# Copied dot products through DRAM, and a reordered block loop, in a gated delta recurrence on eight cores

## The chip, the cores and the metric

The kernel runs on the 8 cores of one Trainium2 chip. Each core computes its own 2 of the 16 sequences of the batch; the cores don't exchange data. The metric is the device time in microseconds of the slowest core. On each core five engines work side by side, each with its own queue of instructions: PE (TensorE, matmuls), DVE (VectorE), ACT (ScalarE), POOL (GpSimd) and SP (SyncE), which here only issues transfers. They wait for one another by semaphores.

## The reference, cut to what matters

The program is two layers of attention, cross attention and feed-forward. The change lies in the first attention, a recurrence with a state matrix per head:

```python
q = silu(conv(x @ Wq.T));  k = silu(conv(x @ Wk.T)) * DK ** -0.5;  v = silu(conv(x @ Wv.T))
a = sigmoid(x @ Wa.T + ba);  beta = sigmoid(x @ Wb.T + bb)
def step(S, xs):
    q_t, k_t, v_t, a_t, b_t = xs
    Sk = einsum('bhvk,bhk->bhv', S, k_t)
    S = a_t[..., None] * S - (b_t[..., None] * (Sk - v_t))[..., None] * k_t[:, :, None, :]
    o_t = einsum('bhvk,bhk->bhv', S, q_t)
    return (S, o_t)
# then layer norm over each head, a gate, the output product Wo, added to x
```

Per core there are 2 sequences, 128 tokens, 16 heads of 128; all of it in float32.

## The kernel before, in words

The recurrence isn't run token by token. Each token's update u solves a triangular system whose coefficients are dot products of keys with keys, and the outputs need dot products of queries with keys. The 128 tokens are cut into NB = 4 blocks of BL = 32; a block has STEPS = 8 steps of N = 4 tokens, and a half-block is G = 4 steps. A lane is one head of one sequence, L = 32 lanes. Within a step DVE solves four tokens one after the other from `rows_k`, the key products within the four (`solve`). What earlier tokens of the same block give comes by near matmuls on PE (`near_matmuls`), over distances of 4, 8 and 16 tokens; what earlier blocks give comes by the far matmuls (`far`, and `multiply_old` for blocks before the last one).

**Where the dot products go.** ACT copies them per head into `near` (within a block) and `dots` (token against all later tokens, 96 partitions). SP stores `near` to DRAM, and `gather(k)` brings, with 14 small transfers from DRAM to DRAM for each block, the pairs within four tokens into `pairs_k` and `pairs_q`. `load_pairs(m)` then spreads the rows of half-block m over all partitions, `rows_k` and `rows_q`. `load_near_far(slot, j, k)` (L470) copies the products of block j with block k + 1 from `dots` into `near_far`, from SBUF to SBUF in eight transfers of 32 KB, in pieces of 128 bytes. SP's queue holds all this in one written order: gather 0, rows of half-blocks 0 and 1, far load 0, gather 1, far load 1, gathers 2 and 3, far load 2, rows of half-block 2, and so on.

**One step n of block k.** DVE's `base` lifts the urgent near product (L632) and subtracts it (L638); before the subtraction it waits for a fold named in the list there. `solve` (L648, L650) ends with L665, which gives `aged4` (even n) or `octet` (odd n). ACT keeps a copy, PE turns the result (`turn`, L1298 or L1290), ACT copies it out (L1175 or L1173), PE multiplies: first the urgent product for the next step (L1316 or L1322), then the deferred ones for later tokens. For n = 3 the deferred ones reach sixteen tokens back and hold keys (c = 0) and queries (c = 1): L1331 and L1332, 16 matmul calls' worth in all. DVE reads deferred products one step later, times a decay (`read_deferred`: L678, L684, L686, L691, L692), into `prod4`, `prod8` and `prod16`, and POOL subtracts them from `wanted` (`fold`, L910; the query part of the sixteen tokens at L932). In the free time of a step DVE does `query` products (L702) and spreads the next coefficients (`space4` L587, `space8` L594).

**POOL's list per block**, in order: far folds (`fold_far`), `ripen`, `query_sum`, folds of steps 1 to 3 with `late_tables` and `weights(2k+1)` among them, `query_sum`, `query_weights(2k)`, the fold of step 4, `ripen`, `tables(2k+2)`, two writes of the past (L954), folds of steps 5 and 6, two more writes, `half_tables`, `span(k+1)` (L854), `weights(2k+2)` (L864, needs the `rows_k` of the next half-block), `fold_queries`, `query_weights(2k+1)`, the fold "4@7".

**The turn to the next block.** PE's `far(k)` needs the past written; it runs an `occupy` (a matmul of 512 columns on ones, L152, which keeps the engine busy), turns the block (L1377), and multiplies (L1386). DVE's `read_far` (L610) needs these, `span`, and the fold "4@7" of the block before. Then come the first base (L627) and the solve, which needs `weights`. `turn_old` (L1350) and `multiply_old` (L1363) handle the blocks before the last one, in steps 2 to 4 and 5 to 6. The banks 4 and 5 hold the deferred sixteen-token products and two of the four far products.

## Time and profile before

| | us |
|---|---|
| median of 3 runs | 760.72 |
| lowest and highest | 755.28, 798.51 |
| the profiled execution | 756.99 |
| its span (core 4, the slowest) | 754.8 |
| spans of the other cores | 747.8 to 754.5 |
| first attention: block loop | about 150 to 366 |

The profile is of one execution, on its slowest core. Times in its rows are us from the first instruction. A timeline row gives the start, the length from the first to the last of the merged instructions, the engine, the line and kind, output and input by tile names (buffer numbers left out), the count, and in brackets the idle time before it and what ended that. PE writes a matmul of float32 as two records. The tile g_moe_down holds `wanted` and `prod_far` in this stage, a_past holds `near`, and a_scalars is one half of `prod16`.

### The profile page before, as it was taken

Reading aid. Unit: us, or ns where it says so; the run is one execution under the profiler, and the core shown is the slowest. Engines: PE = TensorE matmul, PEld = TensorE weight load, DVE = VectorE, ACT = ScalarE, POOL = GpSimd, SP = SyncE. Lnnn points to the kernel's source line nnn. Section 1 sums busy time; section 2 is a strip of 40 time slices with the busy share of each in tenths; the row PEclk is TensorE's granted clock in tenths of the full one; section 3 lists DMA queues with packets and bytes.
Section 4 is the critical chain, followed back from the end, with each engine's and each line's share of the span. In section 5 each row is a group of like instructions: output and inputs, shape, how many; then the busy total and the mean of one; then the engine's idle time right before and its main releaser. Section 6 shows DMA issues by size and latency. Waiting matters only on the chain. (4 is left out here: it accounts for less than half of the span.)

```text
span 754.8 us, 10711 instructions; the slowest of 8 cores (747.8 to 754.8 us)
## 1 busy us (share of the span) xinstructions
PE 600.9 (80%) x3520; PEld 425.2 (56%) x3520; DVE 413.5 (55%) x1235; ACT 259.9 (34%) x847; POOL 267.6 (35%) x336
## 2 busy tenths in 40 slices
PE   0999996877036757785559999899899699899997
PEld 0777775544025537553217666568656445577775
DVE  1488887476076586477494598721255556432222
ACT  1466665413024244211251377521134156121110
POOL 0144445667158868776455019100100300000000
PEclk9999998898656656658789999989999799999999
DMA  4364550141112022016001960088000000000000
GB/s 116 107 157 155 161 157 16 57 106 16 36 56 70 1 71 70 2 56 206 1 0 21 132 177 1 1 294 293 15 12 1 0 1 1 0 1 1 0 1 14
DMA packets 31728, 48.75 MB, mean 65 GB/s; under 512 B 19717, under 2 KB 25367, under 8 KB 30616
## 3 DMA queue, kind: packets, MB, share of 16 engines
q1 hardware_dynamic: 29338, 45.97, 22.0%
q10 hardware_dynamic: 2336, 2.11, 1.2%
q8 instruction: 28, 0.46, 0.3%
q14 instruction: 26, 0.21, 0.1%
HBM read 45.17 MB, written 1.39 MB: 62 GB/s over the span
## 5 line engine op out<-in xcount | busy, mean ns | idle before, releaser
L152 PE MATMUL bank<-g_ones 128*128 128x512 f32 x142 | 84.8, 722 | 7.5 <-PEq L98 7.1
L1264 PE MATMUL bank<-a_xnT,a_wbuf 128*128 128x256 f32 x320 | 74.2, 389 | 0.0
L531 DVE SCALAR_TENSOR_TENSOR a_acc<-bank,a_scalars,a_acc 128x254 f32<-128x254 f32 (+2 forms) x144 | 59.9, 468 | 17.4 <-ACT a_acc L1035 17.4
L1264 PEld LDWEIGHTS bank<-a_xnT,a_wbuf 128*128 128x128 f32 x320 | 61.2, 195 | 9.3 <-issue 0.8
L1150 ACT COPY a_kept_u<-bank 128x128 f32<-128x128 f32 x32 | 8.5, 265 | 117.0 <-DVE a_aged L665 76.3
L152 PEld LDWEIGHTS bank<-g_ones 128*128 128x128 f32 x142 | 29.0, 228 | 32.0 <-issue 28.6
L2285 DVE TENSOR_TENSOR e_hidden<-e_gated,bank 128x256 f32<-128x256 f32 x28 | 11.8, 422 | 61.6 <-PE bank L2347 61.5
L776 POOL TENSOR_TENSOR a_q<-a_acc,a_sig 128x256 f32<-128x256 f32 x16 | 15.5, 966 | 75.5 <-ACT a_sig L1076 75.5
L1298 PE MATMUL bank<-g_ident,a_aged 128*128 128x128 f32 x16 | 6.4, 402 | 40.9 <-DVE a_aged L665 40.9
L1035 ACT ACTIVATE a_acc<-bank,a_scalars 128x256 f32<-128x256 f32 x48 | 23.7, 561 | 39.9 <-POOL a_kb L782 35.4
L1723 ACT ACTIVATE w_moe_up<-w_moe_up,c_low 128x256 f32<-128x256 f32 x64 | 32.0, 500 | 12.7 <-DVE c_low L1612 12.7
L2301 ACT ACTIVATE e_gated<-bank 128x256 f32<-128x256 f32 x28 | 10.8, 384 | 71.0 <-PE bank L2339 68.8
L610 DVE TENSOR_TENSOR g_moe_down<-bank,a_from_block 128x256 f32<-128x256 f32 x24 | 13.0, 613 | 38.3 <-POOL g_moe_down L910 38.3
L910 POOL TENSOR_TENSOR g_moe_down<-g_moe_down,a_prod 128x128 f32<-128x128 f32 (+2 forms) x36 | 24.2, 671 | 26.4 <-DVE a_prod L691 16.3
L2353 PE MATMUL bank<-g_moe_down,e_hidden 128*128 128x256 f32 x112 | 31.4, 404 | 0.5 <-DVE e_hidden L2285 0.5
L1298 PEld LDWEIGHTS bank<-g_ident,a_aged 128*128 128x128 f32 x16 | 2.7, 169 | 49.5 <-DVE a_aged L665 48.7
L2029 ACT ACTIVATE c_probs<-c_probs,c_low 128x128 f32<-128x128 f32 x64 | 24.8, 389 | 14.1 <-DVE c_low L1948 14.0
L2339 PE MATMUL bank<-e_xnT,w_moe_gate 128*128 128x256 f32 x112 | 28.8, 380 | 0.0
L2339 PE MATMUL bank<-e_xnT,w_moe_up 128*128 128x256 f32 x112 | 28.8, 379 | 0.0
L754 DVE RECIPROCAL g_moe_down<-g_moe_down 128x512 f32<-128x512 f32 x8 | 26.5, 3329 | 1.5 <-ACT g_moe_down L1234 1.5
L2280 DVE TENSOR_TENSOR m_hidden<-m_gated,bank 128x256 f32<-128x256 f32 x16 | 6.7, 421 | 37.2 <-ACT m_gated L2301 37.2
L1290 PE MATMUL bank<-g_ident,a_octet 128*128 128x128 f32 x32 | 9.1, 378 | 21.7 <-DVE a_octet L665 21.7
(342 smaller groups left out, 1546.4 us busy)
## 6 DMA issues: line engine op xcount, KB each, us to landing
a_wbuf<-in_a_w SPq DMA_DIRECT2D x16, 640.0 KB, 4.2
a_rows_q<-pairs_q SPq DMA_DIRECT2D x8, 640.0 KB, 4.2
w_moe_gate<-in_e_wg SPq DMA_DIRECT2D x1, 3584.0 KB, 14.4
w_moe_up<-in_e_wu SPq DMA_DIRECT2D x1, 3584.0 KB, 25.2
g_moe_down<-in_e_wd SPq DMA_DIRECT2D x1, 3584.0 KB, 35.8
a_codes<-in_m_codes SPq DMA_DIRECT2D x16, 192.0 KB, 3.5
w_moe_gate<-in_m_scales SPq DMA_DIRECT2D x24, 128.0 KB, 10.2
a_rows_k<-pairs_k SPq DMA_DIRECT2D x7, 384.0 KB, 4.0
```

The lines of the kernel that those rows point to most:

```text
L152: pe.matmul(bank[:, :], g.ones[:, :], bcast(g.ones[:, :], 1, BANK // P), start=True, stop=True)
L531: ins = dve.scalar_tensor_tensor(o, raw_of(h, c)[:, :, 0:T - lag], scalar(h, 4 * c + j), o, ALU.mult, ALU.add)
L610: prodded.rise(dve.tensor_tensor(prod_far[:, c, :, lanes], p_far[j][:, :, c].rearrange("p l x -> p x l"), from_block[:, c:c + BL, lanes], ...
L754: inverted.rise(dve.reciprocal(root[i % 2], root[i % 2]))
L776: pool.tensor_tensor(q_h[p][:, :, :], acc[p][:, 0], sig[p][:, 0], ALU.mult)
L910: folded.rise(pool.tensor_tensor(to, to, by, ALU.subtract))
L1035: return act.activation(acc[p][:, c], raw_of(h, c), ACT.Identity, bias=scalar(h, 12 + c), scale=scalar(h, 4 * c + 3))
L1264: ins = pe.matmul(o, w[:, c, i * P:(i + 1) * P], xnT[:, c, :], start=(c == 0), stop=(c == KT - 1))
L1723: ins = act.activation(probs[:, step % 3, h], probs[:, step % 3, h], ACT.Exp, bias=low[:, step % 3, h:h + 1], scale=-1.0, accum_out=sums[: ...
L2029: ins = act.activation(probs[:, step % 3, i], probs[:, step % 3, i], ACT.Exp, bias=low[:, step % 3, i:i + 1], scale=-1.0, accum_out=sums[: ...
L2339: ins = pe.matmul(p_gu[t % 3][:, o:o + N_TOK], w[:, c, t * P:(t + 1) * P], xnT[:, c, :], start=(c == 0), stop=(c == KT - 1))
L2353: ins = pe.matmul(p_acc[b][:, 0:D], hidden[:, t % 3, b * T:(b + 1) * T], wd[:, t, :], start=(t == 0), stop=(t == tiles - 1))
```

## The change

1. The copied products `dots` get another order (head modulo 4 first). After gather 0 and the first rows, four transfers store them to DRAM (`store_dots`, 96 rows of 6 KB each). A far load then is one transfer of 256 KB from DRAM in pieces of 128 bytes, instead of eight from SBUF. There are four stores and six loads. SP waits for the stores behind gather 1, and issues the three first far loads there, ahead of gathers 2 and 3.
2. `read_far` no longer waits for the fold "4@7" of the block before, only for an older far fold.
3. The key fold over sixteen tokens becomes two, "16ka" of four tokens and "16kb" of eight; only the first is needed by step 5.
4. The query products over sixteen tokens leave step 3: PE computes them after the near matmuls of step 4 (`late_matmuls`), DVE reads them in step 5 (`read_late`), POOL folds them after the fold of step 5 (`fold_late`). The start of the second half of the query accumulation moves from step 4 to step 5.
5. Since the far products share their banks, all eight old multiplies run after step 6, and two old copies of ACT move to step 5. In steps 1 and 2 of blocks 1 and 2 PE gets an `occupy` it didn't have.
6. POOL: `query_weights(2k)` moves behind the fold of step 4, all four writes of the past behind the folds of step 6. DVE: two query products move from step 0 to step 1 and two from step 1 to step 3; the spacing of `space8` moves to the end of the block before.

```diff
-        dots = s.sb("dots", [P, 2, H, 2, FAR])
+        dots = s.sb("dots", [P, 4, 8, 2, FAR])
...
+        dots_dram = nc.dram_tensor("dots_rows", [NB - 1, 4, BL, 16, FAR], F32, kind="Internal").ap()
...
-            mine = [(1, "8_1a"), (2, "8_1b"), (3, "8_2"), (3, "4_2"), (4, "4_3")] if k else []
-            following = [(4, "4_0"), (5, "8_0a"), (5, "4_1"), (7, "8_0b")] if k + 1 < NB else []
+            mine = [(2, "8_1b"), (3, "8_2"), (3, "4_2"), (4, "4_3")] if k else []
+            following = [(4, "4_0"), (5, "4_1"), (7, "8_0"), (7, "8_1a")] if k + 1 < NB else []
...
-        TURN_OLD, MULTIPLY_OLD = {2: (0,), 3: (1,), 4: (2, 3)}, {5: range(4), 6: range(4, 8)}
+        TURN_OLD, MULTIPLY_OLD = {2: (0,), 3: (1,), 4: (2, 3)}, {6: range(8)}
...
+                def store_dots():
+
+                    for i in range(4):
+                        dots_stored.rise(sp.dma_start(dots_dram[:, i].rearrange("j t g x -> j t (g x)"), dots[0:FAR, i].rearrange("p g c t -> p (g c t)")))
+
                 def load_near_far(slot, j, k):
 
-                    for i in range(4):
-                        for c in range(2):
-                            source = dots[j * BL:(j + 1) * BL, :, i::4, c, k * BL:(k + 1) * BL].rearrange("p b q x -> p (b q) x")
-                            near_far_loaded[slot].rise(sp.dma_start(near_far[i * BL:(i + 1) * BL, slot, :, c], source))
+                    source = dots_dram[j].rearrange("i t g x -> (i t) g x")[:, :, k * BL:(k + 1) * BL]
+                    near_far_loaded[slot].rise(sp.dma_start(near_far[:, slot].rearrange("p g c x -> p (g c) x"), source))
...
+                store_dots()
+                gather(1)
+                dots_stored.wait(sp, 4)
                 load_near_far(0, 0, 0)
-                gather(1)
                 load_near_far(1, 0, 1)
+                load_near_far(2, 1, 2)
                 for k in range(2, NB):
                     gather(k)
-                load_near_far(2, 1, 2)
...
-                        folded.wait(dve, folded_by(k - 1, "4@7"))
+                        q_started.wait(dve, 2 * (k - 1))
+                        if k > 1:
+                            folded.wait(dve, folded_by(k - 1, "far_k47"))
...
-                    name = {1: "far_k1" if k else None, 2: "far_k23" if k else None, 3: "8k@2", 4: "far_k47" if k else None, 5: "16k", 6: "16k", 7: "8k@6"}[n]
+                    name = {1: "far_k1" if k else None, 2: "far_k23" if k else None, 3: "8k@2", 4: "far_k47" if k else None, 5: "16ka", 6: "16kb", 7: "8k@6"}[n]
...
+                def read_late(k):
+
+                    late_made.wait(dve, k + 1)
+                    if k > 0:
+                        folded.wait(dve, folded_by(k - 1, "16q"))
+                    for b in range(2):
+                        prodded.rise(dve.tensor_tensor(prod16[b], p_defer16[b][:, 1], from_half[:, 1:CH + 1, lanes_of(b)], ALU.mult))
...
-                        if k > 0 and n in (0, 1):
-                            query(2 * k - 1, (2 * n, 2 * n + 1))
-                        if k > 0 and n in (1, 2):
-                            space8(k, 1, slice(n - 1, n))
+                        if k > 0 and n in (1, 3):
+                            query(2 * k - 1, (n - 1, n))
+                        if k > 0 and n == 2:
+                            space8(k, 1, slice(1, 2))
...
-                            space8(k + 1, 0, slice(0, 1))
...
-                        space8(k + 1, 0, slice(1, 2))
+                        space8(k + 1, 0)
+                        space8(k + 1, 1, slice(0, 1))
...
+                    if n == 5:
+                        q_started.wait(pool, 2 * k)
                     if n == 4:
-                        q_started.wait(pool, 2 * k)
-                        fold(k, "16k", wanted[:, 0, x + N:x + CH], prod8[:, :], "16k1")
-                        prodded.wait(pool, read_by(k, "16q1"))
...
+                        fold(k, "16ka", wanted[:, 0, x + N:x + 2 * N], prod8[:, 0:N], "16k1")
+                        fold(k, "16kb", wanted[:, 0, x + 2 * N:x + CH], prod8[:, N:], "16k1")
...
-                    query_weights(2 * k)
                     fold_near(k, 4)
                     ripen(k, 4)
+                    query_weights(2 * k)
                     if far:
                         ripened.wait(pool, 4 * k + 3)
                         tables(2 * k + 2)
-                        fresh.wait(pool, STEPS * k + 4)
+                    fold_near(k, 5)
+                    fold_late(k)
+                    fold_keys(k, 6)
+                    if far:
+                        fresh.wait(pool, STEPS * k + 7)
                         for e in range(2):
                             write_past(k, octet[:, e], from_half[:, CH], 8 * e)
-                    fold_near(k, 5)
-                    fold_keys(k, 6)
...
-                        if k > 0 and n in (1, 4):
-                            start_query(k, n // 3)
+                        if k > 0 and n in (1, 5):
+                            start_query(k, n // 5)
...
-                            for c, lo in ((0, N), (1, 0)):
-                                o = p_defer16[b][:, c, lo:]
-                                pe.matmul(o, uT16[:, b], spaced8[0][:, b, c, 8 + lo:], start=True, stop=False)
-                                ins = pe.matmul(o, uT8[:, b], spaced8[1][:, b, c, lo:], start=False, stop=True)
+                            ins = defer16(b, 0, N)
...
+                        if n == 4:
+                            prodded.wait(pe, read_by(k, "16k1"))
+                            late_matmuls()
...
-                        else:
+                        if not old or n in (0,1,2):
                             occupy(pe, g, p_turn, 1)
```

## Rows read from the trace of the kernel before

**Rows 1.** Windows of core 4: time, busy us (x) by engine, PEclk, DMA share, GB/s

```profile
210.00:262.00 52.00, 35.52 (x228) 27.15 (x228) 34.32 (x108) 19.17 (x69) 41.42 (x59) 0.61 0.16 46
```

**Rows 2.** Waits, 140 to 350 us: waiting engine and line, releaser, total, times, longest

```profile
DVE g_moe_down L610 <- POOL g_moe_down L910: 38.3, 3, 25.8
...
DVE bank L638 <- POOL g_moe_down L910: 2.4, 3, 1.1
```

**Rows 3.** Timeline of SP's queue: start, us, line, transfer, how many

```profile
155.04 6.09 SPq L474 DMA_DIRECT2D a_near_far<-a_dots  x8
...
176.30 3.98 SPq L459 DMA_DIRECT2D pairs_k<-near_rows  x6
...
195.70 5.25 SPq L474 DMA_DIRECT2D a_near_far<-a_dots  x8
...
201.06 0.53 SPq L482 DMA_DIRECT2D a_rows_k<-pairs_k  x1
```

**Rows 4.** Timeline of POOL at the end of block 0

```profile
184.46 1.26 POOL L854 TENSOR_TENSOR a_from_block<-a_from_block,a_from_half 128x512 f32<-128x512 f32 x1 [0.23 <-POOL a_from_half L811]
...
204.94 0.85 POOL L864 TENSOR_TENSOR a_rows_k<-a_rows_k,a_decay 128x256 f32<-128x256 f32 x1 [19.22 <-DMA a_rows_k<-pairs_k]
```

**Rows 5.** Timeline of DVE at the start of block 1

```profile
209.75 2.16 DVE L610 TENSOR_TENSOR g_moe_down<-bank,a_from_block 128x256 f32<-128x256 f32 x4 [25.84 <-POOL g_moe_down L910]
...
212.44 0.25 DVE L648 TENSOR_TENSOR a_step_prod<-a_rows_k,bank 128x96 f32<-128x96 f32 x1
```

**Rows 6.** Timeline of POOL in the second half of block 1

```profile
236.41 1.14 POOL L875 TENSOR_TENSOR a_rows_q<-a_rows_q,a_ends 128x256 f32<-128x256 f32 x2
...
239.47 1.27 POOL L910 TENSOR_TENSOR g_moe_down<-g_moe_down,a_prod 128x384 f32<-128x384 f32 x1 [1.92 <-ACT g_moe_down L1166]
...
256.39 1.26 POOL L854 TENSOR_TENSOR a_from_block<-a_from_block,a_from_half 128x512 f32<-128x512 f32 x1 [0.22 <-issue]
...
261.75 0.45 POOL L910 TENSOR_TENSOR g_moe_down<-g_moe_down,a_prod 128x128 f32<-128x128 f32 x1
```

**Rows 7.** Timeline of DVE, blocks 1 and 2

```profile
225.12 0.29 DVE L665 TENSOR_TENSOR a_aged<-bank,a_ends 128x128 f32<-128x128 f32 x1
...
227.26 0.30 DVE L632 TENSOR_TENSOR bank<-bank,a_starts 128x128 f32<-128x128 f32 x1 [0.32 <-PE bank L1316]
...
235.24 0.29 DVE L665 TENSOR_TENSOR a_aged<-bank,a_ends 128x128 f32<-128x128 f32 x1
...
237.93 0.62 DVE L684 TENSOR_TENSOR a_prod<-bank,a_from_half 128x192 f32<-128x192 f32 x2 [2.40 <-PE bank L1332]
...
240.77 0.29 DVE L638 TENSOR_TENSOR bank<-g_moe_down,bank 128x128 f32<-128x128 f32 x1 [0.68 <-POOL g_moe_down L910]
...
242.73 0.29 DVE L665 TENSOR_TENSOR a_octet<-bank,a_ends 128x128 f32<-128x128 f32 x1
...
245.26 0.30 DVE L632 TENSOR_TENSOR bank<-bank,a_from_mid 128x128 f32<-128x128 f32 x1 [0.31 <-PE bank L1322]
...
262.43 2.16 DVE L610 TENSOR_TENSOR g_moe_down<-bank,a_from_block 128x256 f32<-128x256 f32 x4 [6.58 <-POOL g_moe_down L910]
...
269.05 1.14 DVE L702 TENSOR_TENSOR a_rows_q<-a_rows_q,a_kept_u 128x512 f32<-128x512 f32 x2
...
304.43 0.30 DVE L632 TENSOR_TENSOR bank<-bank,a_starts 128x128 f32<-128x128 f32 x1 [2.72 <-PE bank L1316]
```

**Rows 8.** Timeline of PE, second half of blocks 1 and 2

```profile
246.90 1.99 PE L1363 MATMUL bank<-a_near_far,g_moe_down 32*128 32x64 f32 x32
...
252.77 2.08 PE L152 MATMUL bank<-g_ones 128*128 128x512 f32 x2
...
256.48 2.42 PE L1386 MATMUL bank<-a_near_far,a_pastT 32*128 32x64 f32 x64
...
304.68 3.69 PE L1363 MATMUL bank<-a_near_far,g_moe_down 32*128 32x64 f32 x64
```

**Rows 9.** DMA issues: tile, count, KB each, median us to landing

```profile
a_dots<-in_a_wo SPq DMA_DIRECT2D x1, 2048.0 KB, 11.2
```

More of the change, by code:

```diff
@@ L346, in layer0_attention @@
         near_far_loaded = [counts(f"near_far_loaded{i}", by=16) for i in range(NB - 1)]
+        dots_stored, late_made = counts("dots_stored", by=16), counts("late_made")
         halved, copied_half = counts("halved"), counts("copied_half")
@@ L679, in read_deferred @@
                     elif n == 4:
-                        if k > 0:
-                            folded.wait(dve, folded_by(k - 1, "16q"))
                         folded.wait(dve, folded_by(k, "8q@2"))
@@ L684, in read_deferred @@
                             prodded.rise(dve.tensor_tensor(prod8[:, :, lanes_of(b)], p_defer16[b][:, 0, N:CH], after[:, N:CH, lanes_of(b)], ALU.mult))
-                        for b in range(2):
-                            prodded.rise(dve.tensor_tensor(prod16[b], p_defer16[b][:, 1], after[:, 1:CH + 1, lanes_of(b)], ALU.mult))
                     else:
-                        last = (k, "16k") if n == 6 else (k - 1, "8q@6")
+                        last = (k, "16kb") if n == 6 else (k - 1, "8q@6")
                         if last[0] >= 0:
@@ L925, in fold_near @@
                         q_started.wait(pool, 2 * k - 1)
+                    if n == 5:
+                        q_started.wait(pool, 2 * k)
                     if n == 4:
[L927 to L933 removed]
+                        fold(k, "16ka", wanted[:, 0, x + N:x + 2 * N], prod8[:, 0:N], "16k1")
+                        fold(k, "16kb", wanted[:, 0, x + 2 * N:x + CH], prod8[:, N:], "16k1")
                     elif n % 2:
@@ L938, in fold_near, with fold_late @@
                         fold_queries(k, n)
+                def fold_late(k):
+                    q_started.wait(pool, 2 * k)
+                    prodded.wait(pool, read_by(k, "16q1"))
+                    folded.wait(pool, folded_by(k, "16q") - 1)
+                    for b in range(2):
+                        to = wanted[:, 1, CH:, lanes_of(b)]
+                        ins = pool.tensor_tensor(to, to, prod16[b], ALU.subtract)
+                    folded.rise(ins)
                 def fold_keys(k, n):
@@ L1060, in copy_dots @@
                         act.copy(near_halves[:, :, :, b, :, h], blocks.rearrange("p c (q i) -> p c q i", q=BL // 8)[:, :, :, 0:N])
[L1061 removed]
+                        dots_out[b].rise(act.copy(dots[0:FAR, h % 4, b * 4 + h // 4, :, :], p_dots[b][0:FAR, BANK // 2:BANK // 2 + 2 * FAR].rearrange("p (c t) -> p c t", c=2)))
                 pack(0)
@@ L1200, in _ @@
                             age_past(k, n)
-                        if old and n in (3, 4):
-                            for i in (2 * n - 6, 2 * n - 5):
+                        if old and n in (3, 5):
+                            for i in (n - 3, n - 2):
                                 copy_old(k, i)
@@ L1302, in turn, with defer16, late_matmuls @@
                     turned.rise(ins)
+                def defer16(b, c, lo):
+                    o = p_defer16[b][:, c, lo:]
+                    pe.matmul(o, uT16[:, b], spaced8[0][:, b, c, 8 + lo:], start=True, stop=False)
+                    return pe.matmul(o, uT8[:, b], spaced8[1][:, b, c, lo:], start=False, stop=True)
+                def late_matmuls():
+                    for b in range(2):
+                        ins = defer16(b, 1, 0)
+                    late_made.rise(ins)
                 def near_matmuls(k, n):
@@ L1355, in multiply_old @@
                     past_out.wait(pe, 4 * k)
-                    near_far_loaded[1].wait(pe, 8 * k)
+                    near_far_loaded[1].wait(pe, k)
                     if k > 1:
-                        near_far_loaded[2].wait(pe, 8)
+                        near_far_loaded[2].wait(pe, 1)
                     for j in range(k):
@@ L1379, in far @@
                             block_turned.rise(ins)
-                    near_far_loaded[0].wait(pe, 8 * (k + 1))
+                    near_far_loaded[0].wait(pe, k + 1)
                     first_turned_out.wait(pe, k + 1)
```

17 lines of the change are left out of this document (5 added, 12 removed).

## The prediction

> **What bounds the kernel now.** I read the table by stretches first. In the second block of the stage that the diff touches, POOL is the fullest engine (41.42 of 52 us), PE and DVE follow at 35, and the granted clock is 0.61, so nearer to the lower of its two levels, 1.2 GHz [rows 1]. No engine is full: a chain bounds this stage. The waits say where it is held: DVE's reads of the far products wait for a POOL fold three times, 38.3 us in all, 25.8 of it once [rows 2].
>
> The queue of SP explains the long one. It issues one transfer after the other: the eight pieces of a far load take 6.09 us the first time, 5.25 later, and two gathers of 14 transfers 19.4 us (176.30 to 195.70), 0.69 each. Only at 201.06 does it come to the key rows of half-block 2 [rows 3]. POOL had ended `span` at 185.7, waits 19.2 us for them and starts at 204.94, 3.9 us after their issue [rows 4]; it needs some 1.25 for them (0.85 and a product of half the size), and then still folds and weights queries for 3.4 us, ahead of and with the fold that DVE waits for. DVE reads the far products at 209.75 and solves at 212.44 [rows 5].
>
> At the later turns nothing is late by DMA. POOL works from the sixteen-token fold (239.47) to the end of `span` (257.65) with one gap of 0.2, and another 4.5 us until the fold "4@7" ends at 262.2 [rows 6]. DVE starts at 262.43 [rows 7], so solves at 265.1; the third turn repeats it.
>
> **Part 1, the transfers.** Between 155.04 and 201.06 SP issues 24 far transfers and three gathers. After: four stores, three gathers, three loads; 24 transfers become seven. From 155.04: four stores, bounded by the 0.53 of the key rows' issue and 0.76 of a first far piece [rows 3], I take 0.45 as these are whole rows: 1.8. A gather, 9.7. Three loads, 0.65 each (5.25/8), 2.0. Two gathers, 19.4. Key rows are issued at 187.9 instead of 201.1. The stores bring 96 partitions x 6 KB x 4 = 2.4 MB; the 2 MB of output weights landed in 11.2 us [rows 9], so they land at about 155 + 13 = 168, and SP's wait for them, which stands behind the gather that ends at 166.5, costs 0 to 3; I take 1. Issue at about 188.7, arrival 3.9 later, POOL's two products 1.25: solve at 193.8. Next bound: POOL's own chain, 2.5 longer after the change (below), ends `span` at 188.2 and with the far read lets the solve start at 190.9, so only 2.9 more is to be had here. Gain of the first turn 212.44 - 193.8 = **18.6**.
>
> The unknown price is a load of 2048 pieces of 128 bytes from DRAM. From below 0.65 us of SP (priced as an instruction, since a gather's transfer with under 100 pieces costs as much as a far piece with 256); from above 5.25 (priced by the piece, eight times 256). I take the lower, and keep both.
>
> Eight old transfers, 2048 pieces of 128 bytes from SBUF to SBUF, pass in 5.25 us [rows 3]. The Trainium skill, "DMA: Bandwidth & Descriptors", section "Why small descriptors are slow (HBM only)", says that small pieces are slow only where HBM is an end of the transfer, and this change makes it one; by that rule the loads land later than their SBUF form did, which changes the sum only if they also hold up what is behind them, rival (b). No row of before has such a load.
>
> **Part 2, the fold wait.** DVE's first far read then needs `span`, the far matmuls and an old fold, not "4@7". Query work on POOL (3.4 us) and that fold then run beside the far read (2.2) and the solve. They push POOL's far folds: 4.7 us after `span` they may begin, far_k1 is done 5.5 after, and DVE wants it about 7 after; hidden. POOL then reaches its next wait for DVE, where it idled 3.4 us, some 1.5 late; hidden too.
>
> **Part 3, block stage, per turn (k=1).** Step 0: the two query products (1.14 [rows 7]) leave the place where DVE, not PE, sets the next base: gain 1.0. They now stand in steps 1 and 3, where the turn-copy-matmul wait has room. Step 4: today DVE ends the solve at 235.53, waits for the deferred matmuls until 237.93, reads 1.7 us of products, then waits for the 384-wide fold; the subtraction runs at 240.77 [rows 7]. With half the matmuls gone, no q_started wait and a 128-wide fold first, it follows after the bare PE round (225.41 to 227.26, 1.85 us) plus 0.4: 237.8. Gain 3.0 [rows 7]. Step 5: eight more matmuls (2.8 at the low clock) and two old transposes stand ahead of the turn: loss 1.0. Step 6: old multiplies no longer delay the turn: 0.7 here, 2.4 in the third turn, whose step-7 base waited 2.72 [rows 7]. An added 512-wide `occupy` in steps 1 and 2: loss 0.3, and about 0.5 back from the higher clock in step 3.
>
> Turn, by POOL: from first sixteen fold to end of `span` it takes 18.2 now [rows 6]; add the moved query weights (2.3) and 0.17 for the split: 20.6. Turn, by PE: all old multiplies come after step 6, 1.99 more for k=1, 3.69 more for k=2, then occupy and transposes 3.7 (252.77 to 256.48), far matmuls 2.4 [rows 8], perhaps 2.0 at a higher clock. Relative to the end of solve 4 (235.53), the next solve starts now at +29.6. After: POOL reaches it at 0.75 + 20.6 + 2.7 = +24.0. PE: a base follows its solve after 1.85, or 2.24 where an octet is turned (243.02 to 245.26), and a step takes 2.75 from base to the end of its solve, so with the loss of 1 base 7 comes at 12.4; last near matmul 12.6, multiplies 4.0, then 3.7 + 2.4 = 22.7, far read and copy 2.5: +25.2. PE bounds, gain 4.4; with 1.2 of steps 0 to 3, **5.6**. For k=2 the multiplies take 7.4 and step 5 loses 1.4: +29.0 against +30.1, gain 1.1 + 1.2 = **2.3**, up to 5 if the long run of multiplies raises the clock. DVE's tail, three query products and 2.6 us of spacing, ends some 4 us before either. Last block: step 0 1.0, step 4 1.0 (its fold wait was the longest of L638, 1.1 [rows 2]): **2.0**.
>
> Everything after the stage is unchanged and moves with it. Nothing else is removed; the copy of the dot products on ACT keeps its size.
>
> **Sum.** 18.6 + 5.6 + 2.3 + 2.0 = 28.5. The profiled execution took 757.0 (span 754.8 and 2.2 around it); it lies between the lower and the middle of the three runs (755.28, 760.72). 757.0 - 28.5 = 728.5, so **728**, with its own range 722 to 736: the lower end takes POOL as the bound of the first turn (2.9 more) and the third turn's other 2.7, the upper 5 us of held issue and 3 lost in the steps.
>
> **Rivals.** (a) *Loads priced by the piece.* Three loads cost SP 5.25 each, key rows are issued at 188.7 + 13.8 = 202.5, solve at 207.6: the first turn gains only 4.8, result 742. For it: far pieces cost more than plain loads. Against: gathers with fewer pieces cost the same. 0.13.
> (b) *Loads from DRAM hold the queue (the other side).* If each load keeps what is issued behind it from starting for over 10.2 us (28.5/3 + 0.65), the key rows come so late that all is given back; at 12 us each: 728 + 3 x 11.35 = 762. For it: nothing in these rows has 2048 pieces; against: 2048 pieces in eight transfers passed in 5.25. 0.04.
> (c) *Turns don't shorten.* PE's later multiplies, occupies and late matmuls eat the turns; only the first turn gains: 757.0 - 18.6 = 738.4. For it: PE bounds my sum over POOL by 1 us in one turn and some 5 in the next. 0.14.
> (d) *No change.* SP's queue is not what held the key rows, but the gathers' own landing. Then 757 less the 4 to 6 of the fold wait, 752. Against: issue to POOL's start is 3.9 us [rows 3, 4], as for a load that starts at once. 0.04.
> Forecast 0.65.
>
> **Chances.** A measurement of this kernel tells about 2% from no change, 742 on the profiled time. Forecast, (c) and half of (a) lie below: faster 0.85; rest of (a) and (d): same 0.11; (b): slower 0.04. Range 718 to 742: it takes in (c) and (a) at its edge.
>
> **What would show it.** SP's queue: key rows issued at 187 to 191; loads of 0.65 each. DVE's first far read with its wait on POOL's `span` or on POOL's key-row product, solve near 194. At later turns a wait on PE's far matmuls (L1386 of before), 46 to 47 us between the solves in place of 52.7, then 50. The wait of L684 on PE gone. Wrong: a far load of several us in SP's queue, a late landing, a new DVE wait for `late_made`, or a turn held by POOL's writes of the past.

## The result: about half a per cent, with the first turn later than before

| | before | after |
|---|---|---|
| median of 20 runs, us | 760.13 | 754.24 |
| lowest of them | 755.28 | 751.36 |
| ratio of after to before, 95% interval | | 0.9944 [0.9925, 0.9962] |
| the profiled execution | 756.99 | 753.53 |
| its span | 754.8 (core 4) | 751.6 (core 3) |

The time is outside the range of 718 to 742, and inside the 2% that counts as no change. In some executions some of the cores run at a visibly lower granted clock and take longer; the ratios leave these executions out, and where few others were left I compare the spans of single cores of one chip above a stated clock.

First SP's queue of the changed kernel, from the first key rows to those of half-block 2, to set against [rows 3].

```profile
151.63 0.43 SPq L487 DMA_DIRECT2D a_rows_k<-pairs_k  x1
...
152.57 11.41 SPq L474 DMA_DIRECT2D dots_rows<-a_dots  x4
164.03 13.31 SPq L461 DMA_DIRECT2D pairs_k<-near_rows  x6
177.38 8.90 SPq L461 DMA_DIRECT2D pairs_q<-near_rows  x8
189.33 3.87 SPq L479 DMA_DIRECT2D a_near_far<-dots_rows  x3
193.24 4.84 SPq L461 DMA_DIRECT2D pairs_k<-near_rows  x6
198.12 5.25 SPq L461 DMA_DIRECT2D pairs_q<-near_rows  x8
203.42 3.93 SPq L461 DMA_DIRECT2D pairs_k<-near_rows  x6
207.38 5.25 SPq L461 DMA_DIRECT2D pairs_q<-near_rows  x8
212.75 0.48 SPq L487 DMA_DIRECT2D a_rows_k<-pairs_k  x1
```

Four stores take SP 11.41 us, gather 1 behind them 22.2 us (164.03 to 186.28) where gathers 2 and 3 take 10.1 and 9.2, and the three loads 3.87. From the first key rows' issue to those of half-block 2 it is 61.1 us. Before it was 47.0 (its first key rows were issued at 154.09, the others at 201.06 [rows 3]); I had forecast 188.7 - 154.1 = 34.6.

The four stores don't share the 11.41 us evenly. Here are single issues of the same queue: line, transfer, count, shortest, median and longest in ns, and when the first and the last started.

```profile
L474 SPq DMA_DIRECT2D dots_rows<-a_dots x4: 667/744/9130, 152.6 to 154.9; - x4
...
L461 SPq DMA_DIRECT2D pairs_k<-near_rows x1: 7340/7340/7340, 164.0 to 164.0; - x1
...
L479 SPq DMA_DIRECT2D a_near_far<-dots_rows x3: 608/1276/1899, 189.3 to 191.3; - x3
```

Three stores are issued in 0.67 to 0.77 us each, and the fourth takes 9.13. The first transfer of gather 1 takes 7.34, its thirteen others 0.7 to 1.4. On the other seven cores these two take 8.7 to 9.1 and 7.0 to 7.3. So an issue isn't dear by itself: single issues are held.

The table by stretches of the changed kernel says what the DMA engines did meanwhile. Columns: window and length, busy us (x instructions) of PE, PEld, DVE, ACT and POOL, PEclk, mean busy share of the 16 DMA engines, GB/s.

```profile
156.00:160.00 4.00, 3.49 (x10) 1.88 (x9) 2.61 (x9) 0.87 (x3) 3.08 (x5) 0.63 0.54 209
160.00:164.00 4.00, 2.70 (x19) 2.57 (x20) 1.95 (x9) 0.64 (x2) 0.45 (x1) 1.00 0.20 83
164.00:177.00 13.00, 9.82 (x43) 5.68 (x42) 9.49 (x35) 3.69 (x10) 9.96 (x17) 1.00 0.20 81
177.00:186.00 9.00, 2.61 (x9) 1.43 (x8) 6.63 (x14) 3.37 (x10) 8.46 (x13) 0.64 0.20 81
```

Once the rows of the first half-blocks have landed, the share stands at 0.20 and the rate at 81 GB/s for 26 us on end. A share that stays this even is not a queue of small work; it reads as a fixed few of the engines at full load: 3 of 16 is 0.19. The single packets of this trace say the same: at each of seven instants from 162 to 187 us exactly three are in flight, and the last of 6 KB ends at 188.90. The store's DRAM side has the dimensions 3 x 32 x 1536, its SBUF side 96 rows.

By the Trainium skill, "DMA: Bandwidth & Descriptors", section "Why a DMA increments its semaphore by 16 and not by 1", a transfer is spread over the largest number of engines, up to 16, that divides the size of the outermost dimension of both its sides. For 3 and 96 that is 3, and the share in these rows agrees.

What followed on the engines, in the timelines of POOL, of PE and of DVE (start, us, engine, line, operation, count, and in brackets the idle time before it and what ended it), against [rows 4] and [rows 5]:

```profile
186.39 1.25 POOL L869 TENSOR_TENSOR a_from_block<-a_from_block,a_from_half 128x512 f32<-128x512 f32 x1 [0.23 <-POOL a_from_half L826]
216.69 0.85 POOL L879 TENSOR_TENSOR a_rows_k<-a_rows_k,a_decay 128x256 f32<-128x256 f32 x1 [29.05 <-DMA a_rows_k<-pairs_k]
...
193.37 3.69 PE L1416 MATMUL bank<-a_near_far,a_pastT 32*128 32x64 f32 x64 [9.31 <-DMA a_near_far<-dots_rows]
...
197.17 2.18 DVE L619 TENSOR_TENSOR g_moe_down<-bank,a_from_block 128x256 f32<-128x256 f32 x4 [11.86 <-PE bank L1416]
...
217.98 0.26 DVE L657 TENSOR_TENSOR a_step_prod<-a_rows_k,bank 128x96 f32<-128x96 f32 x1 [18.20 <-POOL a_rows_k L881]
```

POOL waits 29.05 us for the key rows instead of 19.22. DVE's wait for the fold is gone from the far read, which now runs 12.6 us sooner; but it then waits 18.20 us at the solve, for POOL's product of the same key rows. PE too is held once, 9.31 us, since the first far load lands only at 193.4. The solve starts at 217.98 instead of 212.44. This core's queue began 2.46 us earlier than that of before (151.63 against 154.09), so the first turn lost 8.0 us, where 18.6 were to be gained.

The later turns, from DVE's timeline of the changed kernel:

```profile
240.47 0.29 DVE L674 TENSOR_TENSOR a_aged<-bank,a_ends 128x128 f32<-128x128 f32 x1
240.67 0.61 DVE L699 TENSOR_TENSOR a_prod<-bank,a_from_half 128x192 f32<-128x192 f32 x2
...
242.84 0.30 DVE L647 TENSOR_TENSOR bank<-g_moe_down,bank 128x128 f32<-128x128 f32 x1
...
253.58 0.29 DVE L647 TENSOR_TENSOR bank<-g_moe_down,bank 128x128 f32<-128x128 f32 x1 [2.26 <-POOL g_moe_down L925]
...
263.94 2.20 DVE L619 TENSOR_TENSOR g_moe_down<-bank,a_from_block 128x256 f32<-128x256 f32 x4 [3.77 <-PE bank L1416]
...
267.02 0.26 DVE L657 TENSOR_TENSOR a_step_prod<-a_rows_k,bank 128x96 f32<-128x96 f32 x1
...
314.19 2.20 DVE L619 TENSOR_TENSOR g_moe_down<-bank,a_from_block 128x256 f32<-128x256 f32 x4 [5.65 <-PE bank L1416]
...
316.99 0.25 DVE L657 TENSOR_TENSOR a_step_prod<-a_rows_k,bank 128x96 f32<-128x96 f32 x1 [0.16 <-DVE bank L636]
...
352.06 0.29 DVE L674 TENSOR_TENSOR a_octet<-bank,a_ends 128x128 f32<-128x128 f32 x1
```

| stretch, us | before | after | gain | forecast |
|---|---|---|---|---|
| first solve of block 1 to that of block 2 | 52.7 | 49.0 | 3.6 | 5.6 |
| block 2 to block 3 | 52.7 | 50.0 | 2.7 | 2.3 |
| block 3 to the end of its last solve | 38.4 | 35.4 | 3.0 | 2.0 |

In the trace of before these solves start at 212.44, 265.12 and 317.77, and the last one ends at 356.14. The loop gained 9.3 us for a forecast of 9.9. The books close: 9.3 gained, 8.0 lost, and 2.5 from this core's earlier start make 3.8; the profiled executions differ by 3.5. These are one core of each kernel. As medians over all eight cores of the two executions the three stretches are 52.9, 52.6 and 39.0 us before and 48.2, 49.4 and 35.4 after, gains of 4.7, 3.3 and 3.7.

### The profile page after: what moved, and what is told of

It reads as the page before. It is cut to its first block and busy times, and to the rows that moved or that the text cites. A ratio compares the mean times of both kernels' runs of the same rounds, so it can differ in the third digit from the quotient of the medians.

```text
span 751.6 us, 10700 instructions; the slowest of 8 cores (744.3 to 751.6 us)
## 1 busy us (share of the span) xinstructions
PE 601.4 (80%) x3528; PEld 421.4 (56%) x3528; DVE 418.3 (56%) x1232; ACT 259.9 (35%) x847; POOL 268.2 (36%) x340
## 3 DMA queue, kind: packets, MB, share of 16 engines
q1 hardware_dynamic: 29062, 48.32, 22.6%
q10 hardware_dynamic: 2336, 2.11, 2.0%
HBM read 46.74 MB, written 3.75 MB: 67 GB/s over the span
## 5 line engine op out<-in xcount | busy, mean ns | idle before, releaser
L152 PE MATMUL bank<-g_ones 128*128 128x512 f32 x150 | 92.4, 739 | 7.5 <-PEq L98 7.1
L152 PEld LDWEIGHTS bank<-g_ones 128*128 128x128 f32 x150 | 31.3, 232 | 33.0 <-issue 29.5
L1756 ACT ACTIVATE w_moe_up<-w_moe_up,c_low 128x256 f32<-128x256 f32 x64 | 32.0, 500 | 13.2 <-DVE c_low L1645 13.2
L657 DVE TENSOR_TENSOR a_step_prod<-a_rows_k,bank 128x96 f32<-128x96 f32 (+2 forms) x96 | 21.2, 221 | 23.7 <-POOL a_rows_k L881 18.2
L925 POOL TENSOR_TENSOR g_moe_down<-g_moe_down,a_prod 128x128 f32<-128x128 f32 (+1 forms) x40 | 25.1, 627 | 23.5 <-DVE a_prod L704 9.6
L1654 DVE COPY c_probsT<-bank 128x512 f32<-128x512 f32 x32 | 22.1, 690 | 6.3 <-PE bank L1811 5.5
```

The lines of the kernel that those rows point to most:

```text
L152: pe.matmul(bank[:, :], g.ones[:, :], bcast(g.ones[:, :], 1, BANK // P), start=True, stop=True)
L657: chain.did(dve.tensor_tensor(step_prod[:, i:], rows_k[:, m % 2, gr, at:at + left], bcast(p_u[:, i], 1, left), ALU.mult))
L925: folded.rise(pool.tensor_tensor(to, to, by, ALU.subtract))
L1654: dve.tensor_copy(probsT[:, u % 2], p_turned[u % 2][:, :].rearrange("p (h c t) -> p h c t", h=2, c=2))\
L1756: ins = act.activation(probs[:, step % 3, h], probs[:, step % 3, h], ACT.Exp, bias=low[:, step % 3, h:h + 1], scale=-1.0, accum_out=sums[: ...
```

## The experiments

Times are of the slowest core; ratios are to the kernel before, run on the same chip. Two theories stood against each other at first. **S**: the stores run on 3 DMA engines because of their outermost dimension; they drain for 37 us and hold SP's queue. **V** (volume): it is the way through DRAM as such (3.75 MB written to DRAM by the page of the changed kernel, 2.4 more than before; loads in pieces of 128 bytes), whatever the shape of the stores.

**1. Stores by block.** The same bytes to the same addresses, in three transfers with an outermost dimension of 32 in place of four with one of 3:

```diff
-for i in range(4):
-    dots_stored.rise(sp.dma_start(dots_dram[:, i].rearrange("j t g x -> j t (g x)"), dots[0:FAR, i].rearrange("p g c t -> p (g c t)")))
+for j in range(NB - 1):
+    dots_stored.rise(sp.dma_start(dots_dram[j].rearrange("i t g x -> t i (g x)"), dots[j * BL:(j + 1) * BL].rearrange("p i g c t -> p i (g c t)")))
```

> The kernel after, with the dot products stored in three transfers, one per block of 32 tokens (DRAM side 32 rows x 4 x 6 KB), instead of four whose DRAM side is 3 blocks x 32 rows x 6 KB. Same bytes, same 6 KB pieces, same place in the queue. Theory S (spread): the four stores ran on 3 of the 16 DMA engines, since their outermost dimension is 3; in the trace of after the DMA share is 0.20 at 80 GB/s from 164 to 186 us, and 3/16 is 0.19. Then the three stores take 8 to 10 us in all, gather 1 is issued at 0.7 us per transfer again, the key rows of half-block 2 are issued some 22 us earlier (at about 190 instead of 212.8), and the time falls to about 731 us (726 to 737). Rival V (volume): a store of 2.4 MB to DRAM takes this long whatever its shape; the queue looks as in after and the time stays at 753.

Measured at first: 741.5 us, in the one execution not left out, where 726 to 737 was expected; the stores were issued in 1.6 us, where 8 to 10 was expected. It ran again on another chip:

> The kernel of the run e1 again, for its time. Its trace has shown the three stores issued in 1.6 us where after has 11.4, and 41 us from the first key rows to the key rows of half-block 2 where after has 61.1, before 47.0 and e3 46.5. So it should take about 20 us less than after and 5 to 6 less than e3: a ratio of 0.965 to 0.97 to before. If the stores' later drain costs other loads more than the trace showed, it is slower than e3.

Measured: 737.6 us (737.4 to 738.2) against 760.65, ratio **0.9699 [0.9682, 0.9715]**. SP's queue of that run (core 7), and two stretches of its table:

```profile
152.68 0.43 SPq L487 DMA_DIRECT2D a_rows_k<-pairs_k  x1
...
153.62 3.23 SPq L474 DMA_DIRECT2D dots_rows<-a_dots  x3
156.90 6.43 SPq L461 DMA_DIRECT2D pairs_k<-near_rows  x6
163.37 9.13 SPq L461 DMA_DIRECT2D pairs_q<-near_rows  x8
172.54 3.53 SPq L479 DMA_DIRECT2D a_near_far<-dots_rows  x3
...
195.70 0.49 SPq L487 DMA_DIRECT2D a_rows_k<-pairs_k  x1
```

```profile
157.00:163.00 6.00, 4.28 (x15) 2.52 (x15) 3.62 (x13) 1.48 (x5) 3.57 (x6) 0.74 0.96 334
163.00:172.00 9.00, 7.35 (x36) 5.12 (x37) 6.54 (x25) 2.29 (x7) 4.52 (x7) 1.00 0.56 144
```

The DMA share is now 0.96 at 334 GB/s instead of 0.20 at 81, the stores have landed 12.1 us after their issue (median of its three), and the key rows follow the first ones after 43.0 us instead of 61.1 (40.3 to 43.4 on the eight cores, against 60.5 to 61.1). One edit that changes neither bytes nor addresses takes the ratio from 0.9944 to 0.9699, some 18 us, as much as the key rows come sooner: S is shown.

Yet 43.0 isn't 34.6. While 2.4 MB drain, now at a share of 0.96, the gather behind them is still held: 15.6 us instead of the forecast 9.7. The stores cost 3.23 instead of 1.8, the loads 3.53 instead of 2.0. These make 8.9, less the 1.0 that I had for SP's wait, which here is nothing: nearly all of the 8.4 between 43.0 and 34.6.

**2. Four stores, merged rows.** To exclude that the number of the stores mattered, the DRAM buffer gets the order [4][96][...], so that each of four stores has 96 rows on both sides; a far load becomes four transfers.

```diff
-dots_dram = nc.dram_tensor("dots_rows", [NB - 1, 4, BL, 16, FAR], F32)
+dots_dram = nc.dram_tensor("dots_rows", [4, FAR, 16, FAR], F32)
```

> The kernel after with the four stores kept, each of 96 rows of 6 KB, but the DRAM tensor laid out so that blocks and tokens are one dimension of 96 instead of 3 x 32; a far load is then four transfers of 32 partitions instead of one. Number, bytes and row length of the stores are those of after, only the outermost dimension differs. Theory S: the stores are as fast as in e1, and the time is e1 plus 2 to 5 us of SP for nine more first far transfers, about 735 us (730 to 740). If e1 was fast for another reason (three transfers, or rows taken block by block), this one stays at about 753.

Measured: 741.7 us, in the one execution not left out, above the 730 to 740 expected. The stores in SP's queue of core 2, and a stretch of its table:

```profile
159.72 2.41 SPq L474 DMA_DIRECT2D dots_rows<-a_dots  x4
```

```profile
163.00:172.00 9.00, 6.49 (x26) 4.88 (x26) 5.82 (x23) 1.54 (x5) 3.54 (x6) 0.72 1.00 369
```

The share is 1.00 at 369 GB/s. The four stores are issued in 2.1 to 4.6 us, depending on the core, and the key rows follow the first after 41.4 to 44.9. By cores at a clock of 0.86 or more the median span is 732.0 (38 cores), where the cores of before have 752.2 on this chip (35). Four stores of the same size and target memory as in the changed kernel, with 96 in place of 3, behave as three: the dimension is the cause, not the count.

**3. The transfers alone.** Kernel before, with the order of `dots`, the stores, the loads and the queue order of the changed kernel, and nothing of the loop.

> The kernel before with only the transfers of the change: the new order of the copied dot products, four stores, one transfer per far load, and the new order of SP's queue. Block loop as before. If the loss of after at the first turn is the stores' (theory S or V), the key rows come 14 us later than before and the time is about 769 us (765 to 774). If the loss came from the reordered block loop, it is at or below 757.

Measured: the 22 cores at a clock of 0.86 or more had a median span of 765.4, those of before on that chip 752.2: 13.2 us slower. The key rows follow the first ones after 60.5 to 62.2 us, against 46.6 to 47.3 before: 14 later, as expected. (The ratio of run times, 1.049 [1.042, 1.057], holds cores at a lower clock too, so I don't use it.) The waits between 140 and 350 us of its slowest core: waiting engine, line, releaser, total, times, longest.

```profile
DVE g_moe_down L617 <- POOL g_moe_down L917: 49.4, 3, 36.8
POOL a_rows_k L871 <- DMA a_rows_k<-pairs_k: 30.2, 1, 30.2
```

Against [rows 2] the longest wait of DVE has grown from 25.8 to 36.8: the transfers by themselves make the kernel slower, as here nothing takes the old fold wait away.

**4. The loop alone.** The changed kernel with the SBUF-to-SBUF far loads and the queue order of before.

> The kernel after with the transfers of before: eight transfers from SBUF per far load, no stores, SP's queue in the order of before. The block loop, its folds and waits are those of after. Theory (the parts are independent): key rows at about 201 as before, the first turn gains about 6 us by the fold wait that is gone, the later blocks their 9.3 as in after, so about 742 us (738 to 746). Rival: the reordered loop gains only because the start of block 1 was late; then 750 or more.

Measured: 739.5 and 740.5 us, ratio **0.9696 [0.966, 0.9733]**. POOL's and DVE's rows at the first turn:

```profile
201.67 0.85 POOL L873 TENSOR_TENSOR a_rows_k<-a_rows_k,a_decay 128x256 f32<-128x256 f32 x1 [14.43 <-DMA a_rows_k<-pairs_k]
...
202.96 0.25 DVE L651 TENSOR_TENSOR a_step_prod<-a_rows_k,bank 128x96 f32<-128x96 f32 x1 [12.91 <-POOL a_rows_k L875]
```

Without any transfer changed, the loop gives 3%, some 23 us, and the transfers of the change take some 19 of them back (0.9944). With the stores mended, the way through DRAM brings little. Its ratio of 0.9699, on another chip, is the same within intervals of some 3 us. On this chip, by cores at a clock of 0.885 or more, the median span is 732.1 for the loop alone (26 cores), 729.5 for merged rows (26) and 727.2 for stores by block (12). Key rows follow the first after 46.5 us here, nearly as before, and after 43.0 with stores by block. So of the 12.4 us that fewer instructions of SP were to bring (47.0 to 34.6), the ground of my largest term, some 4 come; the rest is paid back as held issue.

**5a and 5b. One transfer moved.** If the key rows' place in the queue is what the first turn hangs on, they can be issued as soon as they are complete, since gather 1 brings them. It is taken from its old place and put behind far load 1, with the waits that it needs; kernel 5a does this to the loop alone (experiment 4), kernel 5b to the kernel before:

```diff
 load_near_far(1, 0, 1)
+grouped[1].wait(sp, 2 * (2 * N - 1))
+fresh.wait(sp, G)
+k_loaded[0].rise(sp.dma_start(rows_k[:, 0], pairs_k[2 * G:3 * G].partition_broadcast(P)))
 for k in range(2, NB):
     gather(k)
```

> The kernel of the run e3 (block loop of after, transfers of before) with one transfer moved: the key rows of half-block 2 are issued right behind far load 1, ahead of gathers 2 and 3 and far load 2, instead of behind them. Theory Q (the wait at the first turn is nothing but the place of the key rows in SP's queue): in e3 DVE stands 12.9 us at the first solve of block 1 while POOL waits 14.4 us for the rows; both waits go, the bound becomes POOL's span and the far matmuls, and the time is 12 to 13 us below e3's, so about 728 us on a chip where e3 takes 740. Rival: gathers 2 and 3 or the rows' own landing hold it, and the time stays within 3 us of e3's.

> The kernel before with the same single transfer moved: key rows of half-block 2 right behind far load 1. Nothing of the change is in it. Theory Q: POOL ends span at 185.7 in the trace of before, its key products and the folds up to 4@7 follow without a wait, DVE reads the far products at about 190.5 instead of 209.75: 19 us less, a ratio of about 0.975. That would be over four times what the whole change gave. Rival: as in e5, the ratio stays above 0.995.

Measured: 5a 728.45 us (726.5 to 729.9), ratio **0.9575 [0.955, 0.960]**; 5b 742.9 us (742.0 to 743.8), ratio **0.977 [0.9748, 0.9793]**. First SP and DVE in 5a:

```profile
175.33 0.51 SPq L498 DMA_DIRECT2D a_rows_k<-pairs_k  x1
...
190.03 2.19 DVE L616 TENSOR_TENSOR g_moe_down<-bank,a_from_block 128x256 f32<-128x256 f32 x4 [4.61 <-PE bank L1413]
```

then DVE in 5b:

```profile
190.62 2.16 DVE L613 TENSOR_TENSOR g_moe_down<-bank,a_from_block 128x256 f32<-128x256 f32 x4 [6.59 <-POOL g_moe_down L913]
```

In 5a the key rows of half-block 2 follow the first ones, issued at 152.69, after 22.6 us; before it was 47.0. The solve no longer waits at all: the far read is held by PE's far matmuls. In 5b the first far read waits 6.59 us for the fold, just as the second turn does in [rows 7] (6.58), where it was 25.84. One small transfer in another place gives 17.8 us, three times the 5.9 of the whole change, and 5a is faster than both kernels.

**6. The fold wait put back**, in kernel 5a:

```diff
-if k > 1:
-    folded.wait(dve, folded_by(k - 1, "far_k47"))
+folded.wait(dve, folded_by(k - 1, "4@7"))
```

> e5 with one wait put back: DVE's first far read waits again for the fold 4@7 of the block before. In the trace of e5 that fold ends at 192.96 and the read starts at 190.03, so each of the three turns should get up to 3 us longer if the read is what the next solve waits for: 7 to 9 us in all, a ratio of about 0.968 against 0.9575 of e5. Rival: the solve is held by POOL's later work anyway, then within 2 us of e5.

Its ratio of 0.998 [0.992, 1.003] holds cores at a lower clock and tells nothing of the edit. Kernel 5a didn't run on this chip; the nearest that did is that of experiment 7 below. By cores at a clock of 0.885 or more, the 24 of this kernel have a median span of 730.8 and the 24 of experiment 7 one of 723.2: 7.6 us for three waits. The stretches from one block's first solve to the next, from block 0 on, allow the comparison with 5a itself. As medians over the eight cores they are 49.9, 51.5 and 52.1 us here, 46.8, 47.3 and 48.9 in kernel 5a, and 48.4, 47.6 and 49.5 in experiment 7: 10.5 us against the one, 8.1 against the other. The waits show it in kind:

```profile
DVE g_moe_down L615 <- POOL g_moe_down L921: 21.9, 3, 7.7
```

So part 2 of the prediction is right in kind, and the fold wait is worth some 8 to 10 us once the key rows come early; the size rests on these comparisons of cores.

**7. The fold of step 6 ahead of the late folds, in kernel 5a.** The new wait at 253.58 comes from POOL's order. Here POOL does the key fold first.

> e5 with POOL's fold of step 6's keys (0.45 us) ahead of the two late sixteen-token query folds (1.46 us) instead of behind them. DVE waits 2.5, 2.35 and 2.0 us for that key fold at step 7 of blocks 0 to 2 in e5, a wait that the kernel before has not. If the turn hangs on DVE's last step, each turn gets 1.5 us shorter, 4 us in all (0.952). If it hangs on POOL's tables, as the far matmuls' wait for ACT's copy behind them says, the time moves by less than 2 us.

Measured: 728.4 and 736.5 us, ratio 0.9615 [0.9525, 0.9706], which holds the 0.9575 of kernel 5a. DVE's wait for the key fold falls from 2.5 us to at most 1.0, yet the three stretches add up to 145.5 us against 143.0 in kernel 5a. No gain: the turn doesn't hang on DVE's last step.

**8. The spacing of 1536 columns in two halves**, in kernel 5a. In the changed kernel a POOL instruction of 128 columns, next to this DVE instruction (1.75 us; its row also holds one of 512 columns), took 2.11 us, where the same line takes 0.58 in the other turns:

```profile
257.50 2.11 POOL L844 TENSOR_TENSOR a_starts<-a_starts,a_decay 128x128 f32<-128x128 f32 x1
...
257.50 2.67 DVE L601 TENSOR_TENSOR a_spaced<-a_near,a_mask 128x1536 f32<-128x1536 f32 x2
```

> e5 with DVE's spacing at the end of a block, one instruction of 1536 columns (space8 of octet 0 for both sequences), split into two of 768. In the traces of after and e3, one POOL table instruction of 128 columns that starts beside the long spacing takes 2.05 to 2.11 us instead of 0.46 to 0.52, in each of the three turns. Theory L (POOL's instruction waits until the DVE instruction beside it is over): with halves it takes at most 1.3 us, and each turn that POOL or the copy behind it bounds becomes up to 0.8 us shorter, 1 to 2 us in all. Rival: the stretch is by the total amount of DVE work; the POOL instructions together take as long, and the time does not move.

Measured: 730.3 us, ratio 0.9597 [0.9574, 0.962], so no gain over kernel 5a, where 1 to 2 us were expected. The rows of this kernel, POOL and DVE:

```profile
231.20 0.58 POOL L842 TENSOR_TENSOR a_starts<-a_starts,a_decay 128x128 f32<-128x128 f32 x1
231.85 1.25 POOL L824 TENSOR_TENSOR a_from_half<-a_starts 128x128 f32<-128x128 f32 x1
233.18 1.91 POOL L824 TENSOR_TENSOR a_from_half<-a_from_half,a_starts 128x128 f32<-128x128 f32 x2
...
231.85 2.94 DVE L598 TENSOR_TENSOR a_spaced<-a_near,a_mask 128x768 f32<-128x768 f32 x3
```

The single stretch of 2.11 became 1.25 and a stretched pair (1.91 for two, 0.98 for the same pair in the changed kernel, which has no such neighbour there). POOL is held while DVE runs its wide instruction, however that is cut.

**9. Occupies.** In kernel 5a, once without those added in steps 1 and 2, once without the one of the later turns:

```diff
-if not old or n in (0,1,2):
+if not old or n == 0:
```

```diff
-occupy(pe, g, p_turn, 1)
+if k == 0:
+    occupy(pe, g, p_turn, 1)
```

> e5 without the matmuls of 512 columns that the change adds in steps 1 and 2 of blocks 1 and 2 (the step-0 one stays). If they keep the granted clock up for the near matmuls behind them and cost little, the kernel gets slower by 1 to 2 us; if they only stand in the way of the next turn, it gets faster by up to 1 us. My forecast was that they about cancel: within 1 us of e5.

> e5 without the matmul of 512 columns that PE runs between the old multiplies and the transposes at the turns after blocks 1 and 2 (1.87 us from its start to the transposes). In the turn after block 2 PE is the bound (multiplies 6.4 us, no gap up to the far matmuls), so 1.9 us less there if the clock holds; after block 1 PE waits for ACT anyway, so nothing. Expected 1 to 2 us less than e5; if the granted clock falls without it, the far matmuls take longer and it is 0 to 1 us slower.

Measured: 732.8 and 724.9 us, one execution each. Their cores at a clock of 0.885 or more have medians of 720.0 and 720.8, against 723.2 of experiment 7 on that chip. But experiment 7 is slower in the block loop than 5a, from which these two kernels are made: the three stretches and the last block add up to 178.5 and 180.5 us here, 177.8 in kernel 5a and 181.0 in experiment 7. So nothing here speaks for less filling, and a difference of 4 us also lies between the chips (the cores of before have a median of 754.9 on one and 750.7 on the other). Neither is settled.

## Why the prediction was wrong, and where it held

**The step that failed** is the price of the stores in part 1: "four stores, bounded by the 0.53 of the key rows' issue and 0.76 of a first far piece [rows 3], I take 0.45 as these are whole rows: 1.8", and "they land at about 155 + 13 = 168". The last of their packets ended at 188.9, and they cost SP 11.4 us and gather 1 behind them another 12.5. The price of one issue was not the fault: three of the four took 0.67 to 0.77. What I had put at nothing in the sum, and at 5 us in the range, is that issues are held while the stores drain, 9.1 us at the fourth store and 7.3 at the gather's first transfer. I bounded the landing by 2 MB in 11.2 us [rows 9], which is 187 GB/s where the stores had 81, and never set the store's two access patterns beside each other. Term by term, in us of SP's queue:

| term | forecast | after | stores by block (1) |
|---|---|---|---|
| stores | 1.8 | 11.4 | 3.2 |
| gather 1 | 9.7 | 22.2 | 15.6 |
| wait for the stores | 1.0 | 3.0 | 0 |
| three loads | 2.0 | 3.9 | 3.5 |
| gathers 2 and 3 | 19.4 | 19.5 | 19.6 |

The excess of after is 26 us, and the solve came 26.6 later than forecast once the core's earlier start is added (217.98 + 2.46 against 193.8). The miss of the whole time, 754.2 - 728, is 26 too. Of the queue's excess 18.1 us go with the stores' shape (61.1 to 43.0). The rest of the sum held: the loop gained 9.3 for 9.9, though this is close in part by luck, as its three parts missed by -2.0, +0.4 and +1.0.

A second weakness stays with the mended stores, the other 8.4: I took a gather's cost as SP's alone. It depends on what is still draining ahead of it. With that, even stores at a share of 0.96 would have given a first turn of some 10 us, not 18.6: a time of about 736, at the upper edge of my own range for the likeliest case. Measured were 737.6.

**The rivals.** (a), loads priced by the piece: 5.25 each was its price. The three in a row took 0.61, 1.28 and 1.90, the three later ones, with nothing large in flight, 0.52 to 0.57. My 0.65 was right for a load by itself; what comes on top is held issue again. (b), loads that hold the queue, had the right picture, a transfer from or to DRAM that holds what stands behind it, at the wrong transfer: not a load but the stores. The Trainium skill's rule that I weighed, that small pieces are slow only where HBM is an end of the transfer ("DMA: Bandwidth & Descriptors", "Why small descriptors are slow (HBM only)"), changed nothing in the time. The loads landed 5.4 us after their issue (median), an eighth of one from SBUF after 2.0; no run loads 256 KB from SBUF in one transfer, so the rule itself isn't tested. Behind the three loads one issue of the gather took 1.5 us, the others 0.6. (c), turns that don't shorten, is out by the table above. (d), gathers held by their own landing, is out by 5a and 5b: with the queue order alone the wait of 25.84 falls to 6.59, and in 5a no wait for key rows is left at that turn.

**What bounds the kernel** was read rightly: SP's queue, and in it the key rows of half-block 2. Kernel 5b shows it, with 17.8 us for this transfer alone. My first-turn gain of 18.6 was nearly reached that way, without `dots` going through DRAM.

**The fold wait** is gone from DVE's far reads, as the change says, and by experiment 6 it is worth some 8 to 10 us in the three turns once the key rows come early. **Step 4** came out as forecast: base 2.1 us after the solve's end (240.76 to 242.84) instead of 5.2 [rows 7], a gain of 3.1 for 3.0, with the wait on the deferred matmuls gone. **Steps 0 to 3** of block 1, from its first solve to the end of solve 4, took 22.8 us instead of 23.1, a gain of 0.3 for my 1.2. **The turn** took 26.3 us from the end of solve 4 to the next solve for my 25.2. DVE's far read waits for PE, as forecast, but by two things that I had not: PE's transposes waited for ACT's copy, and its far matmuls took 3.12 us at a granted clock of 0.61, not 2.0 to 2.4 (before: 2.42 at 0.80). ACT in turn had waited for the POOL instruction that experiment 8 is about. PE's rows and ACT's:

```profile
256.52 1.52 PE L1407 MATMUL bank<-g_ident,a_past 128*128 128x128 f32 x6
260.35 0.44 PE L1407 MATMUL bank<-g_ident,a_past 128*128 128x128 f32 x2 [2.30 <-ACT a_pastT L1241]
260.72 3.12 PE L1416 MATMUL bank<-a_near_far,a_pastT 32*128 32x64 f32 x64
...
259.73 0.30 ACT L1123 COPY a_from_half<-a_starts 128x128 f32<-128x128 f32 x1 [2.95 <-POOL a_starts L844]
```

That chain from DVE's spacing over POOL and ACT to PE costs little: in experiment 8, where PE waits at most 1.0 us at this place, the stretch from block 1 to block 2 is 47.0 us for 47.3 in kernel 5a, and the next one 49.3 for 48.9 (medians over the eight cores).

**Step 7's wait** of 2.26 us for the key fold was not in my list; I had cleared POOL's later work by its total and not by the order in which DVE needs its pieces. By experiment 7 it costs nothing at the turn.

What stays open: by which mechanism draining stores hold SP's issue, and why at the fourth store and the gather's first transfer. The rows show that they do, and that with the store's shape mended the longest held issue falls from 9.13 us to 2.4 (2.3 to 2.6 over the cores). The occupies are open too.

## What to carry to other kernels

Before pricing a transfer, write down both its access patterns and look at the outermost dimension of each; an even DMA share near k/16 in the table by stretches, here 0.20 for 3/16, is the sign that only k engines carry it. Then ask of a long queue first in which order its consumers need the results: moving one transfer forward gave 17.8 us, and making 24 others into seven, with a store spread over three engines, lost 13. And a queue's cost isn't the sum of its instructions' prices: what is issued behind megabytes in flight waits for them.

## What the runs showed of the hardware that I had not expected

- Stores with outermost dimensions of 3 and 96 ran at a DMA share of 0.20 and 81 GB/s, with three packets in flight; with 32 on either side, at 0.96 and 334 GB/s; with 96 on either side, at 1.00 and 369 GB/s.
- SP's issue isn't free of what it has issued, and the cost falls on single issues. A gather's transfer takes 0.60 to 0.65 us when nothing large is in flight. Behind the slow stores the first took 7.34 and the others 0.7 to 1.4; behind the stores by block the longest took 2.3 to 2.6, depending on the core.
- A load of 2048 pieces of 128 bytes from DRAM costs SP 0.52 to 0.57 us by itself, less than a gather's small transfer, although it brings 256 KB; three in a row cost 0.61, 1.28 and 1.90.
- A POOL instruction of 128 columns takes 2.1 instead of 0.6 us while DVE runs one of 1536 columns, and cutting the DVE instruction moves the stretch to the next POOL instruction.
